# Two graph stages on one core: rows of six groups turned by VectorE, and five PSUM banks in pass three

### What does this kernel compute?

```python
x = layernorm(x + (x + adj @ x))            # x: 4096 x 128 f32, adj: 4096 x 4096 int32 (0 or 1)
def layer(h, w_self, w_neigh):
    return relu(h @ w_self.T + (adj @ h) @ w_neigh.T)      # weights 128 x 128
h = layer(x, w_self_0, w_neigh_0)
h = layer(h, w_self_1, w_neigh_1)
out = layernorm(x + h)
```

### Which lines change?

Groups 0 and 1 are turned as before. The rows of groups 2 to 7 are turned by VectorE in sixteen instructions a group, each of which takes the same 32x32 block of the group's four tiles from `rows` and writes it to its mirrored place in `turned`; TensorE's transposes and ScalarE's copy are left out for them, and the neighbour product waits itself until ScalarE has read bank 2. The block (4, 5) of pass two goes from ahead of chunk 4 of group 7 to ahead of its chunk 2. In pass three tiles use the banks 5, 6, 7, 0 and 3 in turn, where they used 5, 6, 7 and 0.

```diff
-    (7, 0): ((1, 5), (2, 5)), (7, 4): ((4, 5),),
+    (7, 0): ((1, 5), (2, 5)), (7, 2): ((4, 5),),
+TURNED_BY_PE = 2
+BLOCK = 32
-        P3_BANKS = (5, 6, 7, 0)
+        P3_BANKS = (5, 6, 7, 0, 3)
...
             def copy_x1t(s):
-                act.wait_ge(x1_turned, s + 1)
-                nc.scalar.activation(turned[:], ps[:, MA, :], ACT.Copy).then_inc(x1t_ready, 1)
+                if s < TURNED_BY_PE:
+                    act.wait_ge(x1_turned, s + 1)
+                    nc.scalar.activation(turned[:], ps[:, MA, :], ACT.Copy).then_inc(x1t_ready, 1)
...
             def neighbour_product0(s):
                 pe.wait_ge(x1t_ready, s + 1)
+                if s >= TURNED_BY_PE:
+                    pe.wait_ge(rt_copied, s)
...
-                    if s and c == C_TURN:
+                    if 0 < s <= TURNED_BY_PE and c == C_TURN:
                         turn_x1(s - 1)
...
-            for b in ready[:4]:
-                pass2_block(*b)
-            turn_x1(GROUPS - 1)
-            for b in ready[4:6]:
+            for b in ready[:6]:
                 pass2_block(*b)
             neighbour_product0(GROUPS - 1)
...
             for t in range(4, TILES - 1):
-                pe.wait_ge(pass3_read, t - 3)
+                if t >= len(P3_BANKS):
+                    pe.wait_ge(pass3_read, t + 1 - len(P3_BANKS))
...
+            def turn_blocks(s):
+                dve.wait_ge(x1_ready, s + 1)
+                dve.wait_ge(rt_done, s)
+                into = turned[:].rearrange("p (t i) -> p t i", t=GT)
+                for a in range(0, P, BLOCK):
+                    for b in range(0, P, BLOCK):
+                        ins = nc.vector.transpose(into[b:b + BLOCK, :, a:a + BLOCK],
+                                                  rows[a:a + BLOCK, s * GT:(s + 1) * GT, b:b + BLOCK])
+                ins.then_inc(x1t_ready, 1)
...
                     if s and c == C_NORM:
                         normalize(s - 1)
+                        if s > TURNED_BY_PE:
+                            turn_blocks(s - 1)
...
             norm_stats(GROUPS - 1)
             normalize(GROUPS - 1)
+            turn_blocks(GROUPS - 1)
             for _ in range(2):
                 look()
             split_g0_lo(GROUPS - 1)
```

More of the change, by code:

```diff
@@ L555, in pass3_part @@
                         pe.wait_ge(g1_lo, j // GT + 1)
-                    mm = pe.matmul(ps[:, P3_BANKS[t % 4], part * 2 * D:(part + 1) * 2 * D],
+                    mm = pe.matmul(ps[:, P3_BANKS[t % len(P3_BANKS)], part * 2 * D:(part + 1) * 2 * D],
                                    a8[:, t // GT, j, (t % GT) * P:(t % GT + 1) * P], g1parts[:, j, :],
@@ L588, in _ @@
                 pass3_part(t, rest, 1).then_inc(pass3_done, 1)
-            pe.wait_ge(pass3_read, TILES - 4)
-            last_part(most, P3_BANKS[(TILES - 1) % 4]).then_inc(last_most, 1)
+            pe.wait_ge(pass3_read, TILES - len(P3_BANKS))
+            last_part(most, P3_BANKS[(TILES - 1) % len(P3_BANKS)]).then_inc(last_most, 1)
             pe.wait_ge(first_copied, GROUPS)
@@ L808, in _ @@
                 done_a = done_b = 0
-                r, bank, m = rows[:, t % TILES, :], P3_BANKS[t % 4], mv[:, t % 2, :]
+                r, bank, m = rows[:, t % TILES, :], P3_BANKS[t % len(P3_BANKS)], mv[:, t % 2, :]
                 last, u = t - 1, (t - 1) % 2
```

### What does the profiler show before the change?

One profiled execution on the slowest core, in us unless ns is written; L12 is line 12 of the kernel. 1 busy time (PEld: TensorE's weight loads), 2 busy tenths in 40 slices (PEclk: granted clock), 3 DMA queues, 4 the chain that ended last, 5 costly groups with the idle time before them and its releaser, 6 DMA issues.

```text
span 393.4 us, 6627 instructions
## 1 busy us (share of the span) xinstructions
PE 371.2 (94%) x2776; PEld 277.7 (71%) x2776; DVE 196.6 (50%) x630; ACT 50.5 (13%) x109; POOL 34.9 (9%) x72
## 2 busy tenths in 40 slices
PE   0597999999999999999999999999999999999994
PEld 0386677776686676778745665455888888888884
DVE  4704031220400404113094546936369999999975
ACT  3500101010010010101001310015101000001000
POOL 3122121222221222100000000000000000000000
PEclk9999999999999999999999999999999999999999
DMA  7999999999999999950000000002030000000001
GB/s 230 110 110 108 127 107 126 107 116 118 107 127 115 108 126 108 121 59 28 2 27 0 1 2 0 2 0 100 8 108 29 4 24 29 27 2 29 27 29 31
DMA packets 13424, 25.95 MB, mean 66 GB/s; under 512 B 1488, under 2 KB 2512, under 8 KB 13136
## 3 DMA queue, kind: packets, MB, share of 16 engines
q0 software_dynamic: 9216, 16.78, 42.5%
q1 hardware_dynamic: 2448, 6.29, 4.5%
q10 hardware_dynamic: 1728, 2.43, 1.9%
HBM read 71.63 MB, written 4.19 MB: 193 GB/s over the span
## 4 chain that ended last, share of the span: by engine, by line
PE 87%; DMA 10%; DVE 1%; issue 0%; SPq 0%; ACT 0%
PE ps L488 28%; PE ps L556 27%; PE ps L451 23%; DMA a<-in_adj_t 9%; PE ps L505 4%; PE ps L479 2%; PE ps L472 2%; DMA rows<-in_x 1%; PE ps L463 1%; PE ps L578 1%; DVE rows L846 0%; PE ps L436 0%; DVE rows L841 0%; SPq L253 0%; DVE rows L869 0%
## 5 line engine op out<-in xcount | busy, mean ns | idle before, releaser
L451 PE MATMUL ps<-xparts,a 128*128 128x256 f16 x1024 | 121.5, 276 | 5.5 <-DVE xparts L670 2.8
L451 PEld LDWEIGHTS ps<-xparts,a 128*128 128x128 fp8e4 x1024 | 100.7, 99 | 26.9 <-DMA a<-in_adj_t 3.5
L488 PE MATMUL ps<-a,gparts 128*128 128x512 fp8e4 x512 | 116.4, 379 | 0.0
L556 PE MATMUL ps<-stage,a 128*128 128x256 f16 x992 | 109.1, 273 | 0.3 <-DVE rows L846 0.3
L556 PEld LDWEIGHTS ps<-stage,a 128*128 128x128 fp8e4 x992 | 97.0, 98 | 12.1 <-DVE rows L846 0.6
L488 PEld LDWEIGHTS ps<-a,gparts 128*128 128x128 f16 x512 | 50.0, 98 | 56.4 <-issue 2.9
L677 DVE SCALAR_TENSOR_TENSOR rows<-rows,cols,ps 128x512 f32<-128x512 f32 x8 | 6.0, 748 | 92.2 <-PE ps L451 92.2
L846 DVE SCALAR_TENSOR_TENSOR rows<-ps,inv,rows 128x128 f32<-128x128 f32 x124 | 43.1, 348 | 7.7 <-PE ps L556 7.3
L303 POOL DMA_DIRECT2D a<-in_adj_t x64 | 34.1, 533 | 127.7 <-DMA a<-in_adj_t 122.6
L663 DVE TENSOR_TENSOR stage<-stage,a 128x2048 uint32<-128x2048 uint32 x14 | 31.9, 2278 | 0.2
L712 DVE SCALAR_TENSOR_TENSOR gparts<-ps,scale,gparts 128x512 f16<-128x512 f32 x8 | 6.0, 751 | 46.2 <-ACT gparts L332 46.2
(11 more groups left out here) (69 smaller groups left out, 191.9 us busy)
## 6 DMA issues: line engine op xcount, KB each, us to landing
a<-in_adj_t POOLq DMA_DIRECT2D x64, 256.0 KB, 10.0
rows<-in_x SPq DMA_DIRECT2D x4, 512.0 KB, 5.8
x_dram<-rows ACTq DMA_DIRECT2D x8, 256.0 KB, 7.4
xparts<-x_dram SPq DMA_DIRECT2D x2, 1024.0 KB, 5.0
out<-rows SPq DMA_DIRECT2D x7, 256.0 KB, 2.0
out<-rows SPq DMA_DIRECT2D x4, 64.0 KB, 2.1
w1t_sb<-in_w_t ACTq DMA_DIRECT2D x1, 128.0 KB, 6.8
turned<-in_wn ACTq DMA_DIRECT2D x1, 64.0 KB, 4.7
```

The source lines that it names most:

```text
L451: mm = pe.matmul(sums1(s)[:, t, :], a8[:, s, j, t * P:(t + 1) * P], xparts[:, j, :], start=(j == 0 and t % 2 == 0), stop=(j == TILES - 1), ...
L488: mm = pe.matmul(ps[:, acc_bank(g), :], gparts[:, j, part * D:(part + 1) * D], a8[:, g, j, :], start=(first and j == jg * GT and part == 0 ...
L556: mm = pe.matmul(ps[:, P3_BANKS[t % 4], part * 2 * D:(part + 1) * 2 * D], a8[:, t // GT, j, (t % GT) * P:(t % GT + 1) * P], g1parts[:, j, ...
```

### What were the times without the change?

| | before |
|---|---|
| time, median of 3 runs | 395.22 us |
| time of the profiled execution | 395.36 us |
| its span in the profile | 393.4 us |
| TensorE (PE) busy | 371.2 us, 94% of the span |
| VectorE (DVE) busy | 196.6 us, 50% |
| ScalarE (ACT) busy | 50.5 us, 13% |
| share of PE in the chain that ended last | 87% |
| share of DMA in that chain | 10% |

### What happened to the run time?

The edit hardly moved the run time (+0.32%).

The changed kernel took 396.86 us (median of 19 runs, 395.17 to 397.44) and the kernel before 395.22 us (19 runs, 394.69 to 396.69). The ratio is 1.0032, with a 95% interval of 1.0023 to 1.0041: slower by about 0.3%, where a gain was forecast.

The account below looks back on a forecast made before the run. TensorE was taken to bound the stretch; 2.2 us gained in groups 2 to 6, 1.1 us lost in group 7 and 0.29 us saved by the fifth bank made -1.4 us: 393.8 us, 80% range 392.6 to 395.9.

Parts of the forecast that it names:

- TensorE bounds the stretch, and its transposes are on the chain: Stretch the change acts on: a group's transposes are 0.44 us of TensorE in series; six groups leave the chain, 2.6 us.
- A group gains 0.44 us: Groups 2 to 6: taking TensorE's transposes off the chain saves 0.44 us a group, 2.2 us in the sum.
- Sixteen transposes cost 3.5 to 4.5 us: VectorE, each turned group: 0.22 to 0.28 us per transpose, from operations on 128 columns, makes 3.5 to 4.5 us.
- The transposes are hidden in groups 2 to 6: VectorE between the end of normalizing (157.65 us) and the neighbour product (162.88): 5.2 us free, so transposes there are hidden.
- Group 7 waits behind the look steps: Group 7: transposes ahead of two long VectorE steps delay the split and self product; it loses about 1.1 us.
- A wait costs its own length: Unstated in the forecast: group 7's wait enters the sum as about 1.1 us lost, with no term for the clock.
- The fifth bank saves 0.29 us: Pass three: a fifth bank takes away TensorE's one wait, 0.29 us.
- The way to the other side: Slower case: transposes of 0.40 us, 6.4 us a group; five neighbour products wait 1.2 us, last self product 3.7; about 399 us.

### Why was the prediction wrong?

The main cause: in group 7 VectorE's transposes push back the split of `g0`, TensorE stands idle for 2.43 us ahead of the self product, and the granted clock then falls to half, so that the 24 matmuls behind take 6.87 us where they took 5.18. With the two look steps put behind the split, and every transpose kept, the kernel took 392.84 us instead of 396.86.

The forecast was -1.4 us. Longer transposes add 1.25 us in group 7, the smaller gain of groups 2 to 6 adds 0.85 and the lower clock 1.69; the fifth bank saved 0.19 more than was said, and an earlier start of the traced execution 0.44. That makes +1.8 us, which is what the two traces show at the last tile's first sum (387.83 and 389.62 us); the medians differ by 1.64. Without the fall of the clock the change would, by the traces, have been worth next to nothing, so the mispriced transposes took the gain away and the clock made the loss.

- **TensorE bounds the stretch, and its transposes are on the chain.** Right. With VectorE turning only groups 2 to 6 the kernel took 393.1 us beside 395.47 for the kernel before.
- **A group gains 0.44 us.** Too much. The 0.44 us of transposes went, but the neighbour product behind grew from 0.89 to 1.06 us, since its weight load now waits 0.17 to 0.18 us for `turned`. A group gained 0.27 us, five groups 1.35 instead of 2.2.
- **Sixteen transposes cost 3.5 to 4.5 us.** Too little, and the term of the sum that set the rest off. They took 5.05 us, 0.315 us from one to the next. The price was taken from operations on as many columns (0.22 to 0.28 us); one transpose of 128 columns is busy for 303 ns. The Trainium skill, page "VectorE: DVE Perf Modes", section "The three transpose paths", gives 311 ns for a VectorE transpose of 128x128 in bf16. The trace has nearly the same, 303 ns, for another shape and type, 32x128 in f32; sixteen at the page's figure make an estimate of 5.0 us.
- **The transposes are hidden in groups 2 to 6.** Not quite. 5.2 us were free up to the start of the product, and 5.05 were needed, but the weight load of the product wants the turned rows before that. It waited in every one of the five groups, and this is the 0.17 us by which the product grew.
- **Group 7 waits behind the look steps.** The mechanism was right and the size wrong. The self product was to come 1.1 us earlier than before, and came 0.59 us later, at 210.71 instead of 210.12. That is 1.7 us: 1.25 from longer transposes and 0.85 from the smaller gain of five groups, less 0.44 us by which the first stretch of this execution happened to start earlier (a DMA landing at 42.8 us instead of 43.3).
- **A wait costs its own length.** This was never said, but the sum took it for granted and put the clock at nothing; it is the second step that failed. At the forecast price of the transposes TensorE would have stood idle for about 1.2 us (an estimate, 2.43 less 1.25), so the first error opened the way for the second. In the kernel before, a late split that left TensorE idle for 1.67 us did cost no more than the delay: 1.74 us of time for 1.82. With 3.99 us idle the clock fell, and filling that stretch with useless matmuls brought the time from 400.98 to 398.8 us. In the changed kernel, with 2.43 us idle, the traced execution lost 1.69 us to the clock. The Trainium skill, page "TensorE: Matmul & The Clock Gate", section "What's actually happening", says that the array's clock is gated to half when the engine has been idle. The traces agree for 2.43 and 3.99 us of idle time, behind which the granted clock was 0.50; behind 1.67 us it was 1.00.
- **The fifth bank saves 0.29 us.** Right in direction. From the self product of group 7 to the last tile's first sum the kernel with only groups 2 to 6 on VectorE took 177.23 us (208.67 to 385.90), the kernel before 177.71 (210.12 to 387.83): 0.48 us less. The bank was not run alone.
- **The way to the other side** was named as transposes of 0.40 us that stall every group. Its own terms do not add up to the 399 us that it gave: five waits of 1.2 us and one of 3.7 us, less the 2.2 and 0.29 us gained, make about 402 us. The loss came another way: one long stall, in the one group without room, made dearer by the clock.

One thing stays open. With the idle stretch of the changed kernel filled by other matmuls, the median came back by only about 0.6 us by the ratios (1.0032 to 1.0016), while the traces differ by 1.2 us of span. The executions of the changed kernel lie in two clusters, six with a median of 395.6 us and thirteen with one of 397.1. If the clock stayed up in the six, a part of the difference would lie in this mix, but only one of the thirteen was traced and none of the six, and how often the clock falls after such an idle stretch wasn't measured.

### What carries over to other kernels?

Moving work from the bounding engine to an idle one pays only where the idle engine has room in time, not on average; look at the last round of a staged loop, where the next steps of the idle engine are long and have nothing to do with the chain, and put what the chain waits for ahead of them. Price a stall of TensorE with what the granted clock does behind it, by reading the stretches after each idle time. Here reordering saved both the wait and the clock; matmuls of no use put into the gap saved the clock alone, since the self product began as late as before (210.84 us beside 210.71).

### What did the runs show of the hardware?

- A VectorE transpose of 32x128 f32 takes 303 ns and follows the last one after 315 ns, more than a normalization of 128x128 f32 (280 ns from one to the next), though it covers a quarter of the partitions.
- With TensorE idle for 1.67 us the granted clock stayed at 1.00; after 2.43 us idle it was 0.50 in the stretch from 212 to 214 us, one to three microseconds after work had begun again; with 3.99 us idle it fell during the idle time. Behind the last the self product took 2.07 us instead of 1.12, and 5 or 6 matmuls of 512 columns ran in 2 us instead of 11. These are one trace each, and no limit: the fall came 3.7 us after TensorE had stopped in the changed kernel (208.3 to 212.0 us) and 2.6 us after it where 3.99 us were idle (210.5 to 213.1 us).
- A weight load that waited 0.18 us for its operand went with a product 0.17 us longer (0.89 to 1.06 us), even where the matmuls themselves show no idle time.
